# Six early pairs of maxima in a first-stage turn, another order of the turn, low query rows 34 wide

### Which function is being tuned?

```python
xn = layernorm(x)
phi_q, phi_k = elu(q) + 1, elu(k) + 1                    # q, k, v = xn @ W_qkv, 16 heads of 16
attn = (phi_q . cumsum(phi_k v)) / (phi_q . cumsum(phi_k) + EPS)
x = x + attn @ W_out + xn @ (ternary(weight) * alpha).T + bias
xn = layernorm(x)
scores = q @ k.T                                         # 16 heads, 4 key heads, 2048 x 2048
y = softmax(scores / 4) @ v @ Wo + bo
u, w = xn @ Wu[e], xn @ Wv[e]                            # 8 experts of rank 64
out = x + y + sum over the top 2 experts of gate_e * (silu(u) * w) @ Wo[e]
```

### What was edited?

Six slots of early pairs in a turn instead of four, in turns 5 to 16 (74 early pairs in a batch, 50 before), with other banks and waits for them; another order of the pieces of a turn on TensorE, VectorE and GpSimd, and of a few on ScalarE; eight buffers for the columns of maxima instead of four; and low query rows of 34 columns a head instead of 64, whose turning takes eight transposes of 64 columns instead of four of 128.

```diff
@@ -45,13 +45,14 @@
 HPAIRS = H // 2
 SHIFT = 2 * HD
 ROWS2 = SHIFT + 2
+QROW = H * ROWS2 + HALF - ROWS2
 KBLOCKS = S // 512
 UNIT_TILES = RB * KBLOCKS
 PUS = QT * HPAIRS
 GROUPS = QT * KV
 STEPS = GROUPS * KC
 OUT_AT, TURN_AT, PROJ_AT, SHIFT_AT = 2, 4, 6, (6, 14)
-S_RING, M_RING, PROBS_RING, MAX_RING, Q2_RING = 2, 3, 2, 4, 4
+S_RING, M_RING, PROBS_RING, MAX_RING, Q2_RING = 2, 3, 2, 8, 4
 QKV1 = D + 2 * KV * HD
 EPS_LN = 1e-5
 EPS_DEN = 1e-6
@@ -67,9 +68,10 @@
 LAST_KEYS = {13: [(pu, r, 2, S - 512, 256, 3) for pu in range(2) for r in (0, 2)],
              14: [(pu, 0, 4, S - 256, 128, 4) for pu in range(2)],
              15: [(pu, 0, 4, S - 128, 128, 5) for pu in range(2)]}
-EARLY_BY_TURN = {5 + 4 * c + pu: [max_block(pu, r, c) for r in range(RB)] for c in range(2) for pu in range(4)}
-EARLY_BY_TURN.update({13 + pu: [max_block(pu, r, 2) for r in range(RB)] for pu in range(2)})
-EARLY_BY_TURN.update({15: LAST_KEYS[13], 16: LAST_KEYS[14] + [max_block(2, r, 2) for r in range(2)], 17: LAST_KEYS[15]})
+EARLY_FROM, SLOTS = 5, 6
+WHOLE = [max_block(pu, r, c) for c, pus in ((0, 6), (1, 6), (2, 5)) for pu in range(pus) for r in range(RB)]
+EARLY_BY_TURN = {i: WHOLE[(i - EARLY_FROM) * SLOTS:(i - EARLY_FROM + 1) * SLOTS] for i in range(EARLY_FROM, 15)}
+EARLY_BY_TURN.update({15: LAST_KEYS[13] + WHOLE[60:62], 16: LAST_KEYS[14] + WHOLE[62:66], 17: LAST_KEYS[15]})
 EARLY = [(i, slot) for i in sorted(EARLY_BY_TURN) for slot in range(len(EARLY_BY_TURN[i]))]
 EARLY_TILES = [EARLY_BY_TURN[i][slot] for i, slot in EARLY]
 MAXIMA = [max_block(pu, r, c) for pu in range(2, PUS) for r in range(RB) for c in range(KBLOCKS)
@@ -92,7 +94,8 @@
     a, f = i % 2, (i - 1) % 2
     if i == TILES + 1:
         return (((0, 3), (0, 1)), ((0, 0), (1, 3)))[slot]
-    return (((f, 3), (f, 0)), ((a, 3), (a, 0)), ((f, 3), (f, 0)), ((a, 3), (a, 0 if i == TILES else 1)))[slot]
+    return (((f, 0), (f, 1)), ((a, 3), (a, 0)), ((f, 3), (f, 0)), ((a, 3), (f, 3)), ((f, 3), (f, 0)),
+            ((a, 3), (a, 0 if i == TILES else 1)))[slot]
 
 
 def early_after(e):
...
-        qlow = sb("qlow", [P, TILES, H, HALF], BF16)
+        qrows = sb("qrows", [P, TILES, QROW], BF16)
+        qlow = qrows[:, :, 0:H * ROWS2].rearrange("p t (h s) -> p t h s", s=ROWS2)
...
             for i in range(2):
-                g.memset(qlow[:, i * TILES // 2:(i + 1) * TILES // 2, :, :], 0.0).then_inc(s["filled"], 1)
+                g.memset(qrows[:, i * TILES // 2:(i + 1) * TILES // 2, :], 0.0).then_inc(s["filled"], 1)
...
@@ -490,17 +494,15 @@
                 for i in range(-2, TILES + W):
                     if is_tile(i - 1):
                         scale_x1(i - 1)
+                        with_bias_o(i - 1)
                     if is_tile(i) and i < TILES - 1:
                         add_state(i)
-                    if is_tile(i - 1):
-                        with_bias_o(i - 1)
                     if is_tile(i):
                         with_bias0(i)
-                    if is_tile(i - 1):
-                        values(i - 1)
                     if is_tile(i + 1):
                         two_heads(i + 1)
                     if is_tile(i - 1):
+                        values(i - 1)
                         key_parts(i - 1)
                         weigh_experts(i - 1)
                     if is_tile(i + 2):
@@ -652,15 +654,14 @@
                         turn_keys(i)
                     if is_tile(i + 1):
                         copy_x(i + 1)
+                    if is_tile(i + 1):
+                        exp_queries(i + 1)
                     if is_tile(i - 1):
                         copy_x1(i - 1)
                     if is_tile(i + 1):
-                        exp_queries(i + 1)
+                        exp_keys(i + 1)
                     if is_tile(i - 1):
                         high_part(i - 1)
-                    if is_tile(i + 1):
-                        exp_keys(i + 1)
-                    if is_tile(i - 1):
                         high_copies(i - 1)
                     if is_tile(i):
                         take_output(i)
@@ -936,31 +937,36 @@
 
                 for i in range(-2, TILES + W):
                     if i == TILES + 1:
+                        early(i - 1, 5)
                         early(i, 0)
                         early(i, 1)
                     if is_tile(i - 1):
                         residual_0(i - 1)
+                    if i <= TILES:
+                        early(i - 1, 5)
                     if is_tile(i):
                         chunk_state(i)
                     if is_tile(i - 1):
                         normal_x1(i - 1)
                     if is_tile(i - 2):
                         residual_1(i - 2)
+                    if i <= TILES:
+                        early(i, 0)
+                    if is_tile(i + 1):
+                        phi_queries(i + 1)
                     if is_tile(i):
                         mask(i)
                     if is_tile(i - 1):
                         with_biases(i - 1)
                     if is_tile(i + 1):
-                        phi_queries(i + 1)
+                        phi_keys(i + 1)
                     if is_tile(i - 1):
                         best_two(i - 1)
                         middle_part(i - 1)
                         low_part(i - 1)
-                    if is_tile(i + 1):
-                        phi_keys(i + 1)
                     if i <= TILES:
-                        early(i, 0)
                         early(i, 1)
+                    early(i, 2)
                     if is_tile(i - 1):
                         gates(i - 1)
                     if is_tile(i):
@@ -968,14 +974,13 @@
                     if is_tile(i - 1):
                         gate_sum(i - 1)
                         silu(i - 1)
-                    early(i, 2)
+                    early(i, 3)
+                    if is_tile(i - 1):
+                        times_v(i - 1)
+                    early(i, 4)
                     if is_tile(i + 2):
                         statistics_x(i + 2)
-                    if is_tile(i - 1):
-                        times_v(i - 1)
-                    if is_tile(i + 2):
                         normal_x(i + 2)
-                    early(i, 3)
 
                 def maxima(m):
 
@@ -1051,8 +1056,8 @@
 
                     j, n = t_ % W, upto(b, t_)
                     pe.wait_ge(s["xn"], n)
-                    if has_early(t_ - 2, 3):
-                        pe.wait_ge(s["early_read"], early_entry(b, t_ - 2, 3) + 1)
+                    if has_early(t_ - 2, 5):
+                        pe.wait_ge(s["early_read"], early_entry(b, t_ - 2, 5) + 1)
                     for c in range(C):
                         last = t.transpose(bk_(j, 3)[:, c * P:(c + 1) * P], xn[j][:, c * P:(c + 1) * P], ident[:])
                     last.then_inc(s["xnT_ps"], 1)
@@ -1089,8 +1094,8 @@
 
                     j, n = t_ % W, upto(b, t_)
                     pe.wait_ge(s["vaug"], n)
-                    if has_early(t_ - 1, 2):
-                        pe.wait_ge(s["early_read"], early_entry(b, t_ - 1, 2) + 1)
+                    if has_early(t_ - 1, 4):
+                        pe.wait_ge(s["early_read"], early_entry(b, t_ - 1, 4) + 1)
                     for c in range(C):
                         for r in range(4):
                             two = slice(HB * r, HB * (r + 1))
@@ -1160,8 +1165,8 @@
 
                     j, n = t_ % W, upto(b, t_)
                     pe.wait_ge(s["xn2"], n)
-                    if has_early(t_, 3):
-                        pe.wait_ge(s["early_read"], early_entry(b, t_, 3) + 2)
+                    if has_early(t_ + 1, 0):
+                        pe.wait_ge(s["early_read"], early_entry(b, t_ + 1, 0) + 2)
                     for c in range(C):
                         last = t.transpose(bk_(j, 1)[:, c * P:(c + 1) * P], xn2[j][:, c * P:(c + 1) * P], ident[:])
                     last.then_inc(s["xn2T_ps"], 1)
@@ -1221,8 +1226,8 @@
 
                     j, n = t_ % W, upto(b, t_)
                     pe.wait_ge(s["sv"], n)
-                    if has_early(t_ + 1, 2):
-                        pe.wait_ge(s["early_read"], early_entry(b, t_ + 1, 2) + 2)
+                    if has_early(t_ + 1, 4):
+                        pe.wait_ge(s["early_read"], early_entry(b, t_ + 1, 4) + 2)
                     for c in range(ER // P):
                         last = t.transpose(bk_(j, 0)[:, c * P:(c + 1) * P], su[j][:, c * P:(c + 1) * P], ident[:])
                     last.then_inc(s["sT_ps"], 1)
@@ -1257,11 +1262,13 @@
                         pe.wait_ge(s["kt"], upto(b, i - 2) + W)
                         pe.wait_ge(s["qa"], upto(b, RB - 1))
                         if is_tile(i - 1):
-                            pe.wait_ge(s["qkv"], upto(b, i - 1))
+                            pe.wait_ge(s["x1"], upto(b, i - 1))
+                    if slot == 1 and is_tile(i):
+                        pe.wait_ge(s["am"], upto(b, i) * 4)
```

(54 more changed lines are left out.)

### What does the profiler show before the change?

How to read it: one execution, slowest core, us unless ns; L and a number is a source line. 1 busy time by engine, 2 the same in 40 slices (tenths; PEclk the granted TensorE clock), 3 DMA queues, 4 the chain that set the end, 5 groups by cost and what they waited for, 6 DMA issues and landing times.

```text
span 4129.5 us, 76887 instructions
## 1 busy us (share of the span) xinstructions
PE 3939.3 (95%) x30982; PEld 1580.9 (38%) x30982; DVE 3458.9 (84%) x6806; ACT 2714.4 (66%) x3650; POOL 645.1 (16%) x1309
## 2 busy tenths in 40 slices
PE   6999999999899999999989999999998999999999
PEld 4654222222565422222256632222226653222222
DVE  4888999996588899999658889999956888999994
ACT  3445777778444577777844467777784446777777
POOL 4442000000344100000034410000003441000000
PEclk9999999999999999999999999999999999999999
DMA  1000000000000000000000000000000000000000
GB/s 50 14 14 19 1 11 1 11 6 1 14 15 13 18 1 11 1 12 6 1 16 14 14 16 1 11 9 4 6 1 16 14 13 15 1 11 11 1 6 6
DMA packets 43409, 42.48 MB, mean 10 GB/s; under 512 B 8112, under 2 KB 42800, under 8 KB 43056
## 3 DMA queue, kind: packets, MB, share of 16 engines
q1 hardware_dynamic: 43056, 37.57, 2.9%
HBM read 20.78 MB, written 16.78 MB: 9 GB/s over the span
## 4 chain that ended last, share of the span: by engine, by line
PE 85%; DVE 8%; ACT 3%; POOL 2%; issue 2%; POOLq 0%; DVEq 0%; ACTq 0%
PE bank L1345 24%; PE bank L1246 15%; PE bank L1332 10%; PE bank L1335 10%; PE bank L1076 3%; PE bank L1181 3%; PE bank L1190 2%; ACT am L708 2%; DVE mx L917 2%; PE bank L1174 2%; DVE osb L838 2%; PE bank L1066 2%; PE bank L1112 2%; PE bank L1123 2%; PE bank L1127 2%
## 5 line engine op out<-in xcount | busy, mean ns | idle before, releaser
L917 DVE TENSOR_REDUCE mx<-bank 128x1 f32<-128x512 f32 (+2 forms) x4096 | 2550.0, 683 | 106.1 <-PE bank L1246 99.5
L708 ACT ACTIVATE am<-bank 128x1024 f32<-128x1024 f32 x2048 | 1984.8, 1021 | 590.6 <-PE bank L1335 586.1
L1345 PE MATMUL bank<-am,v 128*32 128x512 f32 x8192 | 1091.0, 605 | 2.6 <-ACT am L708 2.6
L1246 PE MATMUL bank<-k,q 64*128 64x512 bf16 (+2 forms) x4224 | 789.6, 380 | 40.0 <-DVE mx L917 22.8
L1332 PE MATMUL bank<-q,k 64*128 64x512 bf16 x4096 | 780.2, 378 | 6.3 <-ACT am L708 1.7
L1335 PE MATMUL bank<-q,k 34*128 34x512 bf16 x4096 | 779.0, 377 | 0.0
L1246 PEld LDWEIGHTS bank<-k,q 64*128 64x128 bf16 x4224 | 197.0, 93 | 1153.0 <-DVE mx L917 1065.4
L516 POOL TENSOR_TENSOR qlow<-mmax,minus_one 128x8 bf16<-128x8 f32 x128 | 29.4, 230 | 2441.0 <-DVE mmax L925 2441.0
L1332 PEld LDWEIGHTS bank<-q,k 64*128 64x128 bf16 x4096 | 201.7, 95 | 253.9 <-ACT am L708 110.1
L1335 PEld LDWEIGHTS bank<-q,k 34*128 34x128 bf16 x4096 | 200.2, 94 | 199.7
L1345 PEld LDWEIGHTS bank<-am,v 128*32 128x32 f32 x8192 | 161.2, 108 | 265.6 <-issue 258.9
(11 more groups left out here) (166 smaller groups left out, 3914.4 us busy)
## 6 DMA issues: line engine op xcount, KB each, us to landing
xin<-in_L_attn_x_dram SPq DMA_DIRECT2D x64, 128.0 KB, 2.0
xres_dram<-xn2T SPq DMA_DIRECT2D x64, 128.0 KB, 1.7
yt<-xres_dram SPq DMA_DIRECT2D x16, 512.0 KB, 3.8
out_dram<-yt SPq DMA_DIRECT2D x16, 512.0 KB, 2.9
wqkv<-in_L_attn_W_qkv_dram SPq DMA_DIRECT2D x1, 768.0 KB, 5.6
wu<-in_L_ffn_Wu_dram SPq DMA_DIRECT2D x2, 256.0 KB, 4.4
wve<-in_L_ffn_Wv_dram SPq DMA_DIRECT2D x2, 256.0 KB, 4.7
woe<-in_L_ffn_Wo_dram SPq DMA_DIRECT2D x1, 512.0 KB, 5.0
```

What stands on the lines that cost most here:

```text
L708: a.activation(probs[step % PROBS_RING][:, 2 * pair:2 * pair + 2, :], score_banks(entry), ACT.Exp, scale=HD ** -0.5).then_inc(s["s_read"], 1)
L917: v.reduce_max(mx[pu % MAX_RING][:, side, r:r + rows, column:column + 1] if rows == 1 else mx[pu % MAX_RING][:, side, r:r + rows, column], ...
L1246: last = mm(banks_of_sides[side][:, i * wide:(i + 1) * wide], q1[half, jj, at:at + P], k1[half, jj // 2, key:key + wide], start=True, stop ...
L1345: last = mm(banks[HB * h:HB * (h + 1), O_BANK, :], v1[:, kc, grp % KV, :], probs[step % PROBS_RING][:, h, :], start=kc == 0, stop=kc == KC ...
```

### How fast was the old version?

| | |
|---|---|
| median of 3 runs | 4133.04 us (4124.84 to 4133.52) |
| the profiled execution's own time | 4131.19 us |
| its span | 4129.5 us |
| PE busy | 3939.3 us (95%) |
| DVE busy | 3458.9 us (84%) |
| ACT busy | 2714.4 us (66%) |
| POOL busy | 645.1 us (16%) |
| chain that ended last | PE 85%, DVE 8%, ACT 3%, POOL 2%, issue 2% |

### Faster or slower?

The kernel now needs 1.7% more time.

| | before | after |
|---|---|---|
| median of 4 runs | 4132.8 us (4124.84 to 4133.52) | 4200.61 us (4198.6 to 4201.21) |
| ratio, with its 95% interval | | 1.0168 (1.015 to 1.0185) |
| span of the profiled execution | 4129.5 us | 4199.5 us |
| first stages, all four batches | 1439.8 us | 1534.6 us |
| second stages, all four batches | 2676.0 us | 2651.2 us |

The change made the kernel 1.7% slower. The two lines on the stages are worked out from the traces: a second stage is counted from the start of its first exponential (L708 before, L709 after) to the start of its last, and a first stage is what lies ahead of it. The second stages gave back 24.8 us, the first stages cost 94.8 us.

A forecast was written before the change was run, and what follows sets the result against it. VectorE's 19.2 us and TensorE's 20.2 us of work wait for each other, 22.5 us a turn: 21 us a batch, less 7.2 in the second stage, near 14, 55 us in four batches. Predicted 4183 us, range 4090 to 4225.

The forecast's parts named there:

- The second stage: Second stage, chain on TensorE alone: 24 pairs fewer at 0.30 us each, 7.2 us less a batch, 29 us in all.
- The price of a pair: Second stage: a pair of maxima is about 0.30 us of the chain on TensorE.
- The turn with six pairs: Middle of the first stage: some 22.5 us a turn instead of 20.75, as VectorE and TensorE wait for each other.
- The waits: Turn with six pairs: sixth pair's bank, fourth pair, normal_x behind its statistics, y1, exponentials and projection, within some 22.5 us.
- That of the fourth pair for the reads of the third: Turn with six pairs: the fourth pair waits for both reads of the third; no size of its own.
- the sum: Turn with six pairs: VectorE some 19.2 us of work, TensorE 20.2, with waits some 22.5 us.
- the second normalization: VectorE in a turn: GpSimd's long addition moves away from it; it takes 1.34 us where the first takes 0.41.
- the wait: Ahead of turn_x: sixth pair read only after the residual, turn_x needs its bank, project_hidden behind; no size of its own.
- 1.75 us to each of twelve turns: First stage: 12 x 1.75 = 21 us more a batch.
- The small terms: Smaller fill at the start may return a few us; eight narrower transposes instead of four cost about as much.

### Why was the prediction right in its direction, and what it left out?

The prediction said 4183 us, about 50 us slower; measured were 4200.61 us, 68 us slower, inside its range of 4090 to 4225.

**The main cause.** Six early pairs in a turn, instead of four, put the sixth pair's read into a loop over VectorE and TensorE: behind the residual, and ahead of turn_x, the transposes of the next x tile, which need its bank. TensorE then waits 2.0 us in every such turn, and in 24 of the 32 its granted clock falls to 0.50 around the end of that wait. The first stages became 94.8 us longer by the spans, the second only 24.8 us shorter. With the order of the change and four pairs the kernel took 4095.83 us, so the order is a gain and the two more pairs cost 104.8 us. With six pairs and the sixth read ahead of the residual it took 4125.4 us, and with the statistics of x moved ahead of the product with v, 4105.04 us: each of the two moves alone takes away the loss against the kernel before (4130.66 us beside them), with the same reductions in the same stage. Still, no kernel with six pairs came below the one with four; the two moves together were not tried.

**The second stage.** Forecast: 24 pairs at 0.30 us each, 7.2 us less a batch. Measured: 24.8 / 4 = 6.2 us, so 0.26 us a pair. The price of a pair was right all the same: against the kernel with the new order and four pairs, whose second stages took 2679.6 us, six pairs gave 28.4 us, 0.30 us a pair. What the forecast lacked is 3.6 us that the rest of the change put on the second stages. It was right that TensorE bounds that stage: it was busy 494.66 of 500 us in it.

**The turn with six pairs.** Forecast: 22.5 us instead of 20.75, by counting where each engine waits for the other. Measured: 22.55 us at full clock, with TensorE busy 20.20 us in it (20.2 forecast) and VectorE 18.5 (19.2 forecast). The waits stand where the forecast named them, though it gave them no sizes: 2.0 us of TensorE ahead of turn_x, 0.95 us of VectorE between the statistics and the normalization of x, and 0.74, 0.65 and 0.80 us of VectorE for y1 (the output of project_hidden), the exponentials and the projection. That of the fourth pair for the reads of the third was only 0.34 us of TensorE. So the total was luckier than its parts: VectorE had 0.7 us less work and 0.7 us more waiting than the sum allowed. The work was over-counted because two operations got shorter, not one: the second normalization went from 1230 to 407 ns on average, as forecast from one row, and the subtraction that makes the remainder of q and k (L852 before, L853 after) from 1165 to 493 ns. In the kernel before, 56 of the 64 instances of each ran beside an addition or multiplication on GpSimd and took 1.35 and 1.26 us; the 8 that did not took 0.41 and 0.49 us, as all 64 do now that none has a GpSimd operation beside it. That the operation on GpSimd is the cause is not shown: no run here moved one alone.

**The step that failed: the clock.** The sum had no term for the granted clock. In 24 of 32 turns in the middle of a first stage, and in one more turn of each batch behind them, TensorE's granted clock fell to 0.50, for 3.41 us, around the end of the wait ahead of turn_x, and the 24 turns took 24.0 to 24.4 instead of 22.55 us. Two matmuls without use in that wait took the falls away and made the kernel 35.75 us faster, their own cost of 6.8 us in a turn without a wait included. This is over half of the measured loss of 68 us, and the forecast had no term for it, though it had named the wait. Why the clock did not fall in the other 8 turns, with the same wait, is open. As an estimate from the windows: if a turn lost the share of its time by which its mean clock was short of 1.00, one at 0.93 would lose 0.07 x 24.05 = 1.7 us, and it lost 24.05 - 22.55 = 1.50 us: the trace agrees nearly.

**What stood against it.** The forecast added 1.75 us to each of twelve turns, 21 us a batch, and left the turns without early pairs as they were. Taken from residual to residual at full clock, eight turns a batch got 1.80 us longer, 14.4 us; three others were even within 0.2 us; and behind the last residual, where the last two turns end, the first stage got 3.8 us longer: together about 18.4 us. The turns without early pairs got shorter, from 18.04 to 17.46 us three times a batch, and the first interval of a batch from 21.01 to 16.80 us: together 5.9 us. Part of that gain is the clock as well: in the first interval the granted clock was 0.84 before and 1.00 after. The falls in the later turns put 11.3 us on top, counted by the turns in which they came (24 x 1.62 and 4 x 1.59 us in all, a quarter of that a batch). 18.4 - 5.9 + 11.3 = 23.8 us, against a measured 94.8 / 4 = 23.7 us a batch. So the omitted clock stood against an omitted gain and too many lengthened turns, and it is by luck that the forecast of 50 came as near to 68 as it did.

**The small terms.** Eight transposes of 64 columns took 0.34 us in the chain, four of 128 took 0.33: even there, where the forecast set the cost of these against the smaller fill. Whether they have a part in the 3.6 us of the second stages is open. The fill of the low query rows, two memsets on GpSimd, went from 6.9 to 3.9 us each. The first residual came at 46.2 us instead of 48.1; that this is the fill is not shown, as it came at 44.1 to 46.8 us in kernels with the same fill.

### What carries over to other kernels?

Work moved from a full stage into the gaps of another one is paid by where it stands there, not by how much there is: with the same six reads the kernel took 4200.61 or 4105.04 us by the place of one statistics call. Follow the loop over all engines for one round (who frees the bank that the next round needs first?), and put a read that frees a bank ahead of whatever else waits for the same event (here worth 75.2 us). When a forecast finds a new wait of TensorE in every round, give it two prices: the wait, here 2.0 us a turn, and the slower clock behind it, here 1.62 us in 24 of 32 turns.

### What did the runs show of the hardware?

- A wait of TensorE of 2.0 us, behind 20 us of nearly full work, came with a fall of the granted clock from 1.00 to 0.50, for 3.41 us, in 24 of 32 turns, and in 8 it did not; with waits of 1.02 and 0.48 us in the same place the granted clock stayed at 1.00 and all 32 turns were alike, 21.56 and 21.02 us. In the turn shown with the fall, project_hidden took 3.18 us instead of 1.89.
- Useless work can make a kernel faster: with two matmuls (1.98 us) in the wait of 2.0 us the granted clock stayed at 1.00 in these turns, and the kernel was 35.75 us faster.
- Eight transposes into two halves of 64 rows take as long as four into 128 (0.34 against 0.33 us in the chain), though each single one still takes 220 ns: in the trace they start in pairs, one for each half, nearly always within 5 ns of each other.
- The same normalization of VectorE took 1.35 us in the 56 turns of the kernel before in which an operation of GpSimd ran beside it, and 0.41 us, less than a third, in the 8 in which none did.
